# A sixteen-layer kernel on one core: scan states written in place in PSUM, and four edits in the local attention

## The chip, the cores and the metric

The kernel runs on one core of a Trainium2 chip. The metric is the device time of one execution in microseconds (us); of the kernel before there are three runs, 3802.67, 3805.45 and 3808.12 us, median 3805.45. The profiler took a further execution, of 3806.85 us, and the times of single instructions come from that one. A core has five engines that work side by side and meet through semaphores: TensorE (PE, with its weight loads as PEld), VectorE (DVE), ScalarE (ACT), GpSimd (POOL) and SyncE (SP, which issues most DMAs). Matmuls write PSUM; DVE and ACT can read and write PSUM and SBUF; in this kernel POOL works on SBUF alone.

## The reference, cut to what matters

Eight batches of 256 tokens with 128 channels pass through sixteen residual blocks. Two kinds of block are touched. The first is the selective scan (twice: `L0_attn_a`, `L2_attn_a`), here in the form of the first one:

```python
def step(h, inp):
    x_t, dt_t, B_t, C_t = inp
    A_bar = 1.0 + A[None] * dt_t[..., None]
    B_bar = B_t[:, None, :] * dt_t[..., None]
    h = A_bar * h + B_bar * x_t[..., None]
    y_t = jnp.sum(C_t[:, None, :] * h, axis=-1)
    return (h, y_t)
```

with 256 inner channels and 16 states to a channel. The second is the local attention (`L1_ffn`, run twice, with two layers in each run):

```python
h = shift_token(x)
q, k, v = jnp.split(h @ wqkv, 3, axis=-1)        # 8 heads of 64 channels
q = l2norm(q) * qs                               # t / clip(norm(t), 1e-12)
k = l2norm(k) * ksc
q, k = rotary_xpos(q, k)                         # x*cos*scale + rotate_half(x)*sin*scale
o = local_attention(q, k, v)                     # q scaled by 8; own and previous window of 64 tokens; softmax
x = x + o @ wo
...                                              # a gated feed-forward follows
```

The other blocks (mixtures of experts, linear attention, gated linear attention, latent, causal and block attention, slots) aren't changed in what they compute.

## The kernel before, in words

**Streams.** The eight batches are four streams of two batches. Every stream passes through the sixteen blocks in order; stream i may begin when stream i-1 has finished the first batch of its first block, so the streams run staggered, and at most times several of them, in different blocks, share the engines. Each stream owns two PSUM banks of 512 columns, `a` and `b`, and a scratch area in SBUF.

**The order of the work.** The code of a block is written as one generator for each engine, which yields the event that its next instruction waits for. A planner (`Core.run`) goes through all generators of all streams and always takes the step that can start first by its own tables of costs (classes `Tensor`, `Scalar`, `Vector`, `Pool`, `Sync`). The order in which it takes them is the order in which each engine executes them on the chip. So any change of a wait or of a cost moves instructions of all streams on all engines, also in blocks that are not edited. Where the planner expects PE to idle with a free bank, it puts in matmuls on constant data (`keep_clock`, `psum<-bf_masks 128x512` in the profile), whose results nobody reads. All operations of an engine pass through one helper, so one line of the profile stands for many places; they are told apart by shape and operands.

**The scan** (class `Scan`). For a batch there are 16 steps, one for each state n, over 2 x 256 columns (two halves of the channels, 256 tokens). POOL writes `h[n % 3]`, the input term, into SBUF (`bx`). ACT writes the decays into bank `b` in two instructions of 255 columns (`decay`). DVE runs the scan along the tokens from `b` and `h` into `h` in SBUF (`scanned`), and multiplies `h` by the row of C, from SBUF to SBUF (`cmul`). PE adds `h` into bank `a` by a matmul with the identity (`acc`). ACT's decays of step n wait for `scanned` of step n-1, since the scan reads bank `b`; POOL's next use of a buffer waits for `acc` three steps back. SP brings the rows of B and C. There are 4 streams x 2 batches x 16 steps in each of the two scan blocks, 256 steps in all.

**The local attention** (classes `Rotated`, `LocalUnit`, `LocalLayer`). For every stream, layer and batch (4 x 4 x 2 = 32 times) the 256 tokens are two tiles of 128, each with one PSUM bank. In a bank come, in a row, k, q and v: a projection, then for k and q the work of `Rotated`. For k: ACT squares the bank, DVE sums the squares by head (128x512 to 128x8), DVE clamps the sum (a `tensor_scalar` of 128x8), ACT takes the inverse norm (Ln, Exp), DVE multiplies the bank by it into `tmp`, DVE writes `tmp` (halves swapped) times the sines into `tok`, POOL writes `tmp` times the cosines, POOL adds the two, PE transposes the sum into the bank. For q: ACT copies the bank into `tmp`, then squares it; DVE multiplies `tmp` by the sines; POOL does the cosines after that; DVE sums squares; the inverse norm isn't multiplied into q but turned into a factor by a second `tensor_scalar` of 128x8, with which the scores are scaled. So 64 of k and 64 of q. v is projected in three pieces, from tokens 0 (128 of them), 64 (128) and 192 (64), so that the second tile's window of keys, 64 to 256, begins at partition 0 of a piece; ACT copies the first two out of PSUM, DVE the third (64x512). A `LocalUnit` (four heads of one tile) then makes scores, the mask and minimum in one DVE instruction (`L419`), the exponentials on ACT, the division on POOL, transposes of the probabilities on PE (for the second tile in pieces of 128 and 64 keys), and the product with v.

The names in the rows: `scratch` is the SBUF of all streams, `psum` their banks, `xpos` the tables of cosines and sines, `w_local` the weights of the local attention, `w_early` and `w_experts` other weight areas that also lend space, `bf_masks` constants.

## Time and profile before

| what | value |
|---|---|
| median of three runs | 3805.45 us (3802.67 to 3808.12) |
| profiled execution | 3806.85 us; its span 3805.6 us |
| PE, PEld busy | 3129.6 us (82%), 1858.3 us (49%) |
| DVE busy | 2524.3 us (66%) |
| ACT busy | 2213.6 us (58%) |
| POOL busy | 1438.9 us (38%) |
| mean granted clock of TensorE | 0.918 |
| the chain that ended last | PE 47%, DVE 20%, ACT 15%, issue 8%, POOL 4% |

The span is the time from the first to the last instruction of the program; 1.25 us of the execution's time lie around it. Busy shares are means over blocks with different limits, and a matmul's end is modelled, so a busy PE isn't PE at its peak. The chain is followed back from the last instruction, at each step to what released it. No engine holds the chain by itself: it goes from one to another with the block that is in hand.

In time the program divides like this: the first scan block runs from about 64 us to 503 us, together with the first experts of the earlier streams; the local attention's first instruction with the `xpos` tables stands at 933 us, its last at 2391 us; the second scan block runs from about 2120 us to 2717 us, while later streams are still in the local attention.

### The profile page before, as it was taken

To read this page: it belongs to the slowest core of one execution; us is meant where nothing else is said; L and a number is where in the kernel's file an instruction comes from. 1 tells how busy PE (TensorE), PEld (TensorE's weight loads), DVE (VectorE), ACT (ScalarE), POOL (GpSimd) and SP (SyncE) were. 2 spreads that over 40 slices of the span, in tenths; PEclk is the share of its full clock that TensorE was granted. 3 is DMA by queue.
4 is the path that set the end of the run, shared out by engine and by line. 5 is a ranking of instruction groups with operands and counts; after the bars stand their busy time and mean duration, and the time that the engine had idled before them with its cause. 6 is when DMAs were issued, how large, how long until landed. Compare 5 with 4: busy or idle time off the path is not lost.

```text
span 3805.6 us, 53017 instructions
## 1 busy us (share of the span) xinstructions
PE 3129.6 (82%) x18560; PEld 1858.3 (49%) x18672; DVE 2524.3 (66%) x6100; ACT 2213.6 (58%) x4826; POOL 1438.9 (38%) x1308
## 2 busy tenths in 40 slices
PE   3677889698888899988989867887877878888987
PEld 1235547463744554545455424653655646644434
DVE  3897984457478777767687798768743454566643
ACT  2545543532555676657666655674875736767853
POOL 1454563352443653313474475444322121121220
PEclk9888999899999999999999889997998978999986
DMA  6243323210400002020000121343334324242220
GB/s 227 90 127 117 96 73 112 78 47 14 123 6 1 1 1 59 22 71 20 30 19 1 45 89 59 119 140 113 107 93 123 89 76 132 77 101 53 49 49 6
DMA packets 216898, 271.98 MB, mean 71 GB/s; under 512 B 39544, under 2 KB 154936, under 8 KB 214584
## 3 DMA queue, kind: packets, MB, share of 16 engines
q1 hardware_dynamic: 192312, 191.11, 17.5%
q0 software_dynamic: 24320, 77.47, 6.6%
q8 instruction: 148, 2.42, 0.3%
q14 instruction: 118, 0.97, 0.1%
HBM read 217.02 MB, written 54.00 MB: 71 GB/s over the span
## 4 chain that ended last, share of the span: by engine, by line
PE 47%; DVE 20%; ACT 15%; issue 8%; POOL 4%; another core or an unknown queue 3%; DMA 1%; SPq 1%; DVEq 0%; POOLq 0%; ACTq 0%
PE psum L327 43%; ACT scratch L371 9%; DVE scratch L393 8%; ACT L363 5%; PE psum L343 4%; DVE scratch L406 4%; POOL scratch L461 3%; DVE scratch L415 2%; DVE scratch L402 2%; DVE scratch L398 1%; SPq L481 1%; ACT psum L371 1%; DVE scratch L419 1%; DVE scratch L411 1%
## 5 line engine op out<-in xcount | busy, mean ns | idle before, releaser
L371 ACT ACTIVATE scratch<-psum 128x512 f32<-128x512 f32 (+5 forms) x1780 | 834.6, 496 | 870.1 <-PE psum L327 641.5
L327 PE MATMUL psum<-scratch 128*32 128x128 f32 (+14 forms) x8016 | 955.0, 326 | 150.6 <-ACT scratch L371 52.6
L461 POOL TENSOR_TENSOR scratch<-scratch 128x512 f32<-128x512 f32 (+3 forms) x536 | 643.3, 1212 | 721.5 <-DVE scratch L423 244.9
L327 PEld LDWEIGHTS psum<-scratch 128*32 128x32 f32 (+9 forms) x8016 | 602.3, 149 | 513.5 <-issue 241.4
L327 PE MATMUL psum<-scratch,w_constants 128*128 128x512 f32 (+2 forms) x848 | 449.5, 626 | 148.3 <-DVE scratch L393 133.2
L371 ACT ACTIVATE scratch<-scratch 128x512 f32<-128x512 f32 (+8 forms) x856 | 396.4, 469 | 260.0 <-DVE scratch L393 171.9
L393 DVE TENSOR_TENSOR scratch<-scratch 128x512 f32<-128x512 f32 (+11 forms) x728 | 442.8, 615 | 68.6 <-ACT scratch L371 56.7
L363 ACT ACT_TABLE_LOAD x356 | 456.7, 1283 | 18.1 <-PE psum L327 9.1
L343 PE MATMUL psum<-w_constants,scratch 128*128 128x128 f32 (+2 forms) x1880 | 330.6, 299 | 89.6 <-POOL scratch L461 42.2
L406 DVE TENSOR_TENSOR_SCAN scratch<-psum,scratch 128x512 f32<-128x512 f32 (+1 forms) x320 | 349.4, 1103 | 49.6 <-ACT psum L371 23.2
L371 ACT ACTIVATE psum<-scratch 128x255 f32<-128x255 f32 (+1 forms) x528 | 224.1, 458 | 270.7 <-DVE scratch L406 256.3
L415 DVE TENSOR_REDUCE scratch<-psum 128x2 f32<-128x512 f32 (+2 forms) x336 | 224.4, 676 | 197.5 <-PE psum L327 148.6
L343 PEld LDWEIGHTS psum<-w_constants,scratch 128*128 128x128 f32 (+2 forms) x1880 | 227.7, 147 | 223.3 <-issue 69.4
L327 PE MATMUL psum<-scratch,w_early 128*128 128x512 f32 (+10 forms) x848 | 281.4, 467 | 60.1 <-DVE scratch L393 44.5
L327 PEld LDWEIGHTS psum<-scratch,w_constants 128*128 128x128 f32 x848 | 145.3, 206 | 311.2 <-DVE scratch L393 224.2
L467 POOL DMA_INDIRECT scratch<-L_experts_rows_dram,scratch x112 | 111.0, 991 | 491.4 <-PE psum L327 355.9
L461 POOL TENSOR_TENSOR scratch<-scratch,xpos 128x512 f32<-128x512 f32 x128 | 176.2, 1382 | 296.1 <-DVE scratch L393 277.5
L327 PE MATMUL psum<-w_local,scratch 128*128 128x512 f32 (+3 forms) x608 | 266.0, 549 | 22.7 <-ACT scratch L371 9.1
L327 PE MATMUL psum<-scratch,w_local 128*128 128x128 f32 (+5 forms) x1064 | 265.5, 384 | 15.9 <-ACT scratch L371 12.5
L393 DVE TENSOR_TENSOR scratch<-psum,scratch 128x512 f32<-128x512 f32 (+3 forms) x440 | 206.6, 476 | 104.6 <-ACT scratch L371 65.3
L393 DVE TENSOR_TENSOR scratch<-scratch,psum 128x384 f32<-128x384 f32 (+2 forms) x276 | 138.8, 508 | 141.0 <-PE psum L327 82.5
L327 PE MATMUL psum<-scratch,w_experts 128*128 128x128 f32 (+1 forms) x1296 | 186.6, 292 | 44.5 <-DVE scratch L402 19.2
(106 smaller groups left out, 4099.7 us busy)
## 6 DMA issues: line engine op xcount, KB each, us to landing
scratch<-b_and_c_out SPq DMA_DIRECT2D x256, 256.0 KB
slots_out<-scratch SPq DMA_DIRECT2D x112, 128.0 KB
q_stack<-scratch SPq DMA_DIRECT2D x72, 192.0 KB, 2.7
scratch<-q_out SPq DMA_DIRECT2D x96, 96.0 KB
scratch<-slots_in SPq DMA_DIRECT2D x16, 512.0 KB
q_out<-scratch SPq DMA_DIRECT2D x40, 192.0 KB, 2.6
scratch<-slots_in SPq DMA_DIRECT2D x16, 448.0 KB
scratch<-q_stack SPq DMA_DIRECT2D x24, 288.0 KB
```

Of the source, the lines that this page charges most:

```text
L327: return self.engine.matmul(out, lhsT, rhs, start=start, stop=stop, **kw)
L343: return self.engine.transpose(out, src, ident)
L363: self.engine.add_instruction(mybir.InstLoadActFuncSet(name=self.nc.get_next_instruction_name(), act_func_set_id=self.table))
L371: return self.engine.activation(out, src, function, **kw)
L393: return self.engine.tensor_tensor(out, a, b, op)
L398: return self.engine.tensor_scalar(out, src, *args)
L402: return self.engine.scalar_tensor_tensor(out, a, scalar, b, *args)
L406: return self.engine.tensor_tensor_scan(out, a, b, *args)
L411: return self.engine.tensor_copy(out, src)
L415: return self.engine.tensor_reduce(out, src, axis, op, **kw)
L461: return self.engine.tensor_tensor(out, a, b, op)
L467: return self.engine.indirect_dma_start(out, out_offset, src, in_offset)
```

## The change: what it does

Five edits go together.

- The scan writes its states over the decays, in bank `b` in PSUM, and no longer into `h`; the multiplication by C reads bank `b` and writes `h`. The decays of step n now wait for `cmul` of step n-1 (they waited for `scanned`).
- In `Rotated` for q the sines' product reads the projection's bank in PSUM and waits for ACT's squares (it read the copy in SBUF and waited for that copy); POOL's cosines wait for ACT's copy alone, and only the sum waits for the sines.
- The clamp: the sums of squares go into every second column of a 128x8x2 tile whose other columns hold 1e-24 (one memset a layer), and a `tensor_reduce` with maximum over the pairs gives the clamped sums. Both `tensor_scalar` of 128x8 go: the factor -8 moves into the tables for k, and the mask's sign turns.
- v is projected in two pieces of 128 tokens; ACT copies both. The second tile's probabilities are placed 64 columns further in their buffer, so that both transposes are of 128x128, and the product with the first piece uses partitions 64 to 127.
- The planner's costs change in three lines (`tensor_scalar` with pointers, `match_replace`, POOL's `tensor_tensor`); the first is shown below.

```diff
-    for name, s in (("q", scale), ("k", (f(1.0) / scale).astype(f))):
+    for name, s in (("q", scale), ("k", (f(-8.0) / scale).astype(f))):
...
-        out[f"band64_{t}"] = np.where((d >= 0) & (d <= 64), 0.0, NEG)
+        out[f"band64_{t}"] = np.where((d >= 0) & (d <= 64), 0.0, -NEG)
...
-        self.spend(66 + cols(out) / (1.92 if twice else 0.96), twice)
+        pointers = 60 * sum(not isinstance(a, float) and a is not None for a in args[:2])
+        self.spend(66 + pointers + cols(out) / (1.92 if twice else 0.96), twice)
...
-                    e.wait_ge(*(yield self["scanned", bt, n - 1]))
+                    e.wait_ge(*(yield self["cmul", bt, n - 1]))
...
-                e.tensor_tensor_scan(flat, self.b, flat, 0.0, ALU.mult, ALU.add).then_inc(*self.post("scanned", bt, n))
+                e.tensor_tensor_scan(self.b, self.b, flat, 0.0, ALU.mult, ALU.add).then_inc(*self.post("scanned", bt, n))
...
-                e.tensor_tensor(h, h, over(self.rings[r][:, 1:2, :], [P, D, T]), ALU.mult).then_inc(*self.post("cmul", bt, n))
+                e.tensor_tensor(h, self.B2, over(self.rings[r][:, 1:2, :], [P, D, T]), ALU.mult).then_inc(*self.post("cmul", bt, n))
...
+        e.wait_ge(*(yield b["squares", self.tag]))
+        if not self.is_k:
+            self.dve_sines(e, self.bank)
+        e.tensor_reduce(self.clamped[:, :, 0], heads(self.squares), AX, ALU.add).then_inc(*b.post("rope", "raw_squares", self.tag))
+        e.wait_ge(*(yield b["rope", "raw_squares", self.tag]))
+        e.tensor_reduce(self.ss, self.clamped, AX, ALU.max).then_inc(*b.post("rope", "sum_squares", self.tag))
         if self.is_k:
-            e.wait_ge(*(yield b["squares", self.tag]))
-            e.tensor_reduce(self.ss, heads(self.squares), AX, ALU.add).then_inc(*b.post("rope", "raw_squares", self.tag))
-            e.wait_ge(*(yield b["rope", "raw_squares", self.tag]))
-            e.tensor_scalar(self.ss, self.ss, 1e-24, None, ALU.max).then_inc(*b.post("rope", "sum_squares", self.tag))
...
-        else:
-            e.wait_ge(*(yield b["rope", "in_sbuf", self.tag]))
-            self.dve_sines(e)
-            e.wait_ge(*(yield b["squares", self.tag]))
-            e.tensor_reduce(self.ss, heads(self.squares), AX, ALU.add).then_inc(*b.post("rope", "sum_squares", self.tag))
-            e.wait_ge(*(yield b["rope", "inverse_norm", self.tag]))
-            e.tensor_scalar(self.ss, self.ss, -8.0, -8.0e12, ALU.mult, ALU.max).then_inc(*b.post("rope", "factor", self.tag))
...
-        e.wait_ge(*(yield b["squares", self.tag]))
-        e.wait_ge(*(yield b["rope", "sines", self.tag]))
+        e.wait_ge(*(yield b["rope", "sines" if self.is_k else "in_sbuf", self.tag]))
         e.tensor_tensor(heads(self.tmp), heads(self.tmp), over(self.cos_t, [P, H, HD]), ALU.mult).then_inc(*b.post("rope", "cosines", self.tag))
         e.wait_ge(*(yield b["rope", "cosines", self.tag]))
+        e.wait_ge(*(yield b["rope", "sines", self.tag]))
         e.tensor_tensor(self.tok, self.tok, self.tmp, ALU.add).then_inc(*b.post("rope", "rotated", self.tag))
...
-    CHUNKS = {0: [(0, P)], 1: [(1, P), (2, 64)]}
+    CHUNKS = {0: [(0, slice(0, P))], 1: [(0, slice(P // 2, P)), (1, slice(0, P))]}
...
-        for c, first, n in self.value_chunks(t):
-            t0 = bt * TOKENS + first
-            e.wait_ge(*(yield before))
-            e.matmul(bank[0:n, :], self.h[:, t0:t0 + n], self.w[f"wqkv{d}"][:, 2 * self.inner:3 * self.inner]).then_inc(*b.post("proj", "proj_v", d, bt, c))
-            before = b[self.value_key(bt, c)]
+        first = bt * TOKENS + t * P
+        e.wait_ge(*(yield b["q", d, bt, t]))
+        e.matmul(bank, self.h[:, first:first + P], self.w[f"wqkv{d}"][:, 2 * self.inner:3 * self.inner]).then_inc(*b.post("proj", "proj_v", d, bt, t))
...
-        for c, first, n in self.value_chunks(t):
-            if c == 2:
-                e.wait_ge(*(yield b["proj", "proj_v", d, bt, c]))
-                e.tensor_copy(self.v[0:n, c, :], bank[0:n, :]).then_inc(*b.post(*self.value_key(bt, c)))
```

What stands where in the engines' order is shown at three places, each of the kernel before and of the changed one. Names in brackets are the semaphores that an instruction waits for, with the engine that raises them at the end; lines of helpers move by one or two.

ACT at the first scan's beginning (stream 0 alone, steps 0 and 1; `128x255` are decays), before:

```order
L371 ACTIVATE scratch<-scratch 128x512 [waits softplus_act]
L371 ACTIVATE psum<-scratch 128x2 [waits dx_dve]
L371 ACTIVATE psum<-scratch 128x255 x2
L371 ACTIVATE psum<-scratch 128x255 [waits scanned_dve]
L371 ACTIVATE psum<-scratch 128x255
```

and in the changed kernel:

```order
L371 ACTIVATE scratch<-scratch 128x512 [waits softplus_act]
L371 ACTIVATE psum<-scratch 128x2 [waits dx_dve]
L371 ACTIVATE psum<-scratch 128x255 x2
L371 ACTIVATE psum<-scratch 128x255 [waits cmul_dve]
L371 ACTIVATE psum<-scratch 128x255
```

Nothing moved but the wait: the decays of step 1 stand behind the product with C of step 0 where they stood behind its scan.

DVE in the first scan block where stream 1 has joined stream 0 (`SCALAR_TENSOR_TENSOR` with `psum` is the scan, `TENSOR_TENSOR` the product with C; `rows_0_2` is the row of stream 0 in ring 2), before:

```order
L406 SCALAR_TENSOR_TENSOR scratch<-psum,scratch 128x512 [waits bx_pool]
L393 TENSOR_TENSOR scratch<-scratch 128x512 [waits rows_1_1,scanned_dve]
L406 SCALAR_TENSOR_TENSOR scratch<-psum,scratch 128x512 [waits decay_act]
L393 TENSOR_TENSOR scratch<-scratch 128x512 [waits rows_0_2,scanned_dve]
L406 SCALAR_TENSOR_TENSOR scratch<-psum,scratch 128x512 [waits bx_pool,decay_act]
L393 TENSOR_TENSOR scratch<-scratch 128x512 [waits rows_1_2,scanned_dve]
```

and in the changed kernel:

```order
L407 SCALAR_TENSOR_TENSOR psum<-psum,scratch 128x512 [waits bx_pool,decay_act]
L407 SCALAR_TENSOR_TENSOR psum<-psum,scratch 128x512 [waits decay_act]
L393 TENSOR_TENSOR scratch<-psum,scratch 128x512 [waits rows_0_3,scanned_dve]
L393 TENSOR_TENSOR scratch<-psum,scratch 128x512 [waits rows_1_2,scanned_dve]
L407 SCALAR_TENSOR_TENSOR psum<-psum,scratch 128x512 [waits bx_pool,decay_act] x2
```

One stream's scan and product alternated with the other's; now two scans follow each other, and then two products.

POOL at the first keys and queries of the local attention (`scratch,xpos` is a product with the cosines, `scratch 128x512` the sum; DMA rows belong to experts of other streams), before:

```order
L461 TENSOR_TENSOR scratch<-scratch,xpos 128x512 [waits rope_dve]
L461 TENSOR_TENSOR scratch<-scratch,xpos 128x512 [waits rope_dve,squares_act]
L467 DMA slots_in<-scratch 1920x128 [waits token_act,router_dve]
L467 DMA slots_in<-scratch 1920x128 x7
L467 DMA scratch<-L_experts_rows_dram,scratch 128x1028 [waits router_dve]
L461 TENSOR_TENSOR scratch<-scratch 128x512 [waits rope_pool] x2
```

and in the changed kernel:

```order
L463 TENSOR_TENSOR scratch<-scratch,xpos 128x512 [waits rope_dve] x2
L463 TENSOR_TENSOR scratch<-scratch 128x512 [waits rope_pool] x2
L463 TENSOR_TENSOR scratch<-scratch,xpos 128x512 [waits rope_act]
L463 TENSOR_TENSOR scratch<-scratch 128x512 [waits rope_dve,rope_pool]
L463 TENSOR_TENSOR scratch<-scratch,xpos 128x512 [waits rope_act]
```

The cosines of the queries wait for ACT's copy (`rope_act`) where all of them waited for DVE's sines (`rope_dve`), and the sum took over that wait.

Over the whole program the changed kernel issues 532 of the planner's clock-keeping matmuls where the one before issues 640, the 32 matmuls of the third piece of v go, and 288 transposes that gave 64 rows give 128.

## Rows read from the trace of the kernel before

**Rows 1.** The page: the chain's shares of the span by engine.
```profile
PE 47%; DVE 20%; ACT 15%; issue 8%; POOL 4%; another core or an unknown queue 3%; DMA 1%; SPq 1%; DVEq 0%; POOLq 0%; ACTq 0%
```
**Rows 2.** Windows: length, busy us of PE, PEld, DVE, ACT, POOL; clock; DMA.
```profile
60.00:510.00 450.00, 338.09 (x1266) 181.41 (x1278) 387.23 (x547) 228.79 (x447) 231.55 (x186) 0.89 0.34 104
930.00:2120.00 1190.00, 1053.45 (x6495) 608.43 (x6511) 851.09 (x2436) 743.08 (x2087) 533.35 (x511) 0.94 0.11 30
2120.00:2720.00 600.00, 480.65 (x2255) 272.52 (x2268) 491.26 (x910) 372.13 (x792) 300.75 (x247) 0.91 0.33 99
```
**Rows 3.** Chain of waits, same three windows: shares by line.
```profile
by line: issue 24.7%; PE psum L327 18.9%; DVE scratch L406 17.4%; DVE scratch L393 14.4%; DVE scratch L402 5.6%; ACT scratch L371 4.0%; ACT psum L371 2.9%; ACT L363 2.9%; POOL scratch L461 2.3%; POOL slots_in L467 1.9%; DMA scratch<-b_and_c
...
by line: PE psum L327 52.8%; PE psum L343 8.7%; ACT scratch L371 6.5%; DVE scratch L393 6.3%; POOL scratch L461 5.3%; DVE scratch L415 3.6%; DVE scratch L419 2.2%; issue 2.0%; DVE w_early L419 2.0%; DVE scratch L411 1.7%; DVE scratch L406 1
...
by line: PE psum L327 31.8%; issue 16.4%; DVE scratch L393 8.9%; ACT scratch L371 7.0%; ACT L363 6.4%; DVE scratch L406 5.5%; POOL scratch L461 5.0%; DVE scratch L402 3.5%; ACT psum L371 3.2%; DVE scratch L415 2.2%; PE psum L343 1.7%; POOL 
```
**Rows 4.** Groups by shape, 60 to 510 us: count, busy us, mean ns.
```profile
L393 DVE TENSOR_TENSOR scratch<-scratch 128x512 f32<-128x512 f32 x142 | 140.5, 995 | 3.3 <-ACT scratch L371 2.0 <-issue 0.3
```
**Rows 5.** The same group, 2120 to 2720 us.
```profile
L393 DVE TENSOR_TENSOR scratch<-scratch 128x512 f32<-128x512 f32 x144 | 129.3, 901 | 2.2 <-ACT scratch L371 1.2
```
**Rows 6.** Timeline, stream 0 alone: start, duration, engine, instruction, idle before.
```profile
72.53 0.87 ACT L371 ACTIVATE psum<-scratch 128x255 f32<-128x255 f32 x2 [1.29 <-DVE scratch L406]
72.53 0.69 DVE L393 TENSOR_TENSOR scratch<-scratch 128x512 f32<-128x512 f32 x1
73.43 1.22 DVE L406 TENSOR_TENSOR_SCAN scratch<-psum,scratch 128x512 f32<-128x512 f32 x1 [0.21 <-ACT psum L371]
74.55 1.26 POOL L461 TENSOR_TENSOR scratch<-scratch 128x512 f32<-128x512 f32 x1 [0.21 <-DMA scratch<-b_and_c_out]
74.69 1.67 DVE L393 TENSOR_TENSOR scratch<-scratch 128x512 f32<-128x512 f32 x1
```
**Rows 7.** Timeline, streams 0 and 1 together in their scans.
```profile
149.12 1.21 DVE L406 TENSOR_TENSOR_SCAN scratch<-psum,scratch 128x512 f32<-128x512 f32 x1
153.89 0.66 DVE L393 TENSOR_TENSOR scratch<-scratch 128x512 f32<-128x512 f32 x1
161.40 1.21 DVE L406 TENSOR_TENSOR_SCAN scratch<-psum,scratch 128x512 f32<-128x512 f32 x1
```
**Rows 8.** Window of L406 alone: scans in pairs; the clock after the count.
```profile
117.00:170.00 53.00, 31.41 (x26) 0.81 0.40 126
```
**Rows 9.** Groups by shape, whole span: what goes, and stand-ins.
```profile
L393 DVE TENSOR_TENSOR scratch<-scratch,xpos 128x512 f32<-128x512 f32 x128 | 121.5, 955 | 29.9 <-ACT scratch L371 29.6
L461 POOL TENSOR_TENSOR scratch<-scratch,xpos 128x512 f32<-128x512 f32 x128 | 176.2, 1382 | 296.1 <-DVE scratch L393 277.5 <-DVE scratch L398 10.1 <-ACT scratch L371 6.9
L398 DVE TENSOR_SCALAR scratch<-scratch 128x8 f32<-128x8 f32 x136 | 54.0, 402 | 9.2 <-ACT scratch L371 8.5
L415 DVE TENSOR_REDUCE scratch<-scratch 128x4 f32<-128x32 f32 x104 | 16.7, 179 | 10.2 <-ACT scratch L371 9.5
L393 DVE TENSOR_TENSOR scratch<-psum,scratch 128x512 f32<-128x512 f32 x224 | 150.9, 683 | 75.5 <-ACT scratch L371 39.1 <-PE psum L327 21.3 <-remote 13.1
L411 DVE COPY scratch<-psum 64x512 f32<-64x512 f32 x32 | 21.6, 676 | 14.1 <-PE psum L327 14.1
L327 PE MATMUL psum<-w_local,scratch 128*64 128x512 f32 x64 | 35.2, 632 | 0.9 <-ACT scratch L371 0.8
L343 PE MATMUL psum<-w_constants,scratch 128*128 128x128 f32 x1608 | 301.5, 300 | 75.5 <-POOL scratch L461 42.2 <-ACT scratch L371 10.3 <-DVE scratch L393 9.6
L343 PE MATMUL psum<-w_constants,scratch 128*64 128x128 f32 x160 | 38.6, 296 | 0.0
L327 PE MATMUL psum<-bf_masks 128*128 128x512 bf16 x528 | 169.3, 410 | 9.4 <-DVE scratch L393 3.1 <-issue 1.6 <-ACT scratch L371 1.4
```
**Rows 10.** Timeline, local attention: a clamp, and transposes that wait.
```profile
1250.22 1.25 DVE L398 TENSOR_SCALAR scratch<-scratch 128x8 f32<-128x8 f32 x1
1250.28 1.12 PE L343 MATMUL psum<-w_constants,scratch 128*128 128x128 f32 x4 [2.83 <-POOL scratch L461]
```

53 lines of the change are left out of this document (25 added, 28 removed).

## The prediction

> **What bounds the kernel now.** I read the chain's shares first: PE holds 47% of the span, DVE 20%, ACT 15% [rows 1]; no engine is the bound throughout, so an edit is worth what its own stage makes of it. Then the windows of the three stages that the change touches [rows 2]. In the first scan block DVE is busy 387 of 450 us, in the local attention PE 1053 of 1190, in the second scan block DVE and PE share it (491 and 481 of 600). Then the chain inside those windows [rows 3], to turn busy time into time that counts. In the first scan block DVE's three largest lines hold 17.4 + 14.4 + 5.6 = 37.4%, 168 us, so 0.43 of DVE's busy time lies on the chain. In the local attention PE holds 61.5%, 732 us, 0.69 of its busy time; DVE's five lines 15.8%, 188 us, 0.22; POOL 5.3%, 63 us, 0.12. In the second scan block DVE's four lines hold 20.1%, 121 us, 0.25. A microsecond taken from an engine in a stage is counted at that share. This is a choice: it is too little where the streams queue behind one engine, too much where a wait of equal length stands beside it.
>
> **Scans, the gain.** The product with C is to be read as two populations. Uncontended it takes 0.66 to 0.69 us [rows 6, 7], but its mean is 0.995 us in the first block and 0.901 in the second [rows 4, 5]; row 74.69 shows why, a product of 1.67 us that started while POOL's product of 74.55, two SBUF inputs too, was running [rows 6]. The 224 products of the same shape that read PSUM and SBUF have a mean of 0.683 us [rows 9]; I take that for all 256. First block: 128 x (0.995 - 0.683) = 39.9 us, at 0.43 it is 17. Second: 128 x (0.901 - 0.683) = 27.9 us, at 0.25 it is 7. The groups hold 14 and 16 other products, so this is an estimate by the mean. Gain 24 us, between 0 (if only waits shrink that others fill) and 68.
>
> **Scans, the price.** Decays of the next step began when the scan ended, at the same time as the product (both at 72.53, [rows 6]). Now they come after the product: where one stream is alone a step grows from 2.16 us (72.53 to 74.69) by 0.68. The 16 steps of stream 0's first batch have no other stream beside them: +11 us. Behind the waiting decays on ACT stands nothing that could run there, and DVE and PE wait for them. With two streams, 7 steps took 12.28 us (149.12 to 161.40, [rows 7]), 1.75 each, DVE without a gap. The new order runs scan, scan, product, product; the first stream's decays of 0.87 us have only the second one's product of 0.66 to hide under, and with 0.1 us of release some 0.31 us a pair stay open: 0.16 a step, 26 such steps [rows 8], +4. In the rest of the first block 86 steps are spread over 340 us among experts. The decays' line has 2.9% of the chain there, 13 us [rows 3], about what the 16 lonely steps make by themselves (16 x 0.87); so I count 0, with 86 x 0.68 = 59 as the upper end. In the second block it has 3.2%, 19 us, of 128 x 0.87 = 111: 0.17. So 128 x 0.68 x 0.17 = +15, between 0 and 87. A scan that writes PSUM doesn't occur before. The difference that the memory makes for a product is 0.02 us (0.683 against 0.66), a whole decay instruction that writes PSUM takes 0.44 (0.87 for two): between 0 and 0.44 for each of 256; I take 0.02, by the nearest row on DVE itself, at the shares above +2 (upper end 128 x 0.44 x (0.43 + 0.25) = 38). Scans together: -24 + 11 + 4 + 15 + 2 = +8 us.
>
> What PSUM costs DVE has a rule that speaks against this edit and the next: the Trainium skill, VectorE: DVE Perf Modes, in the section on the TRN2 errata, gives 58 cycles of overhead to a VectorE instruction from SBUF and 120 to one from PSUM. By it (an estimate from that page) each of the 256 + 64 instructions that change over would lose 65 ns, 21 us of DVE, some 7 at the shares; the rows here show 0.02 us.
>
> **Values.** The third piece's projection goes, 32 matmuls of 64 rows in two passes each, 35.2 us of PE [rows 9]: at 0.69, 24 us. Its copy on DVE goes, 32 x 0.676 = 21.6 us: at 0.22, 5. ACT copies two pieces as before. 288 transposes that gave 64 rows give 128: 300 against 296 ns [rows 9], 288 x 0.004, +1. The end points are 0 and 57 us.
>
> **Clamp.** Two `tensor_scalar` of 128x8 for a pair of k and q, 128 in all, mean 0.402 us, make way for 128 reductions; the nearest is 128x4 from 128x32 with 0.179 us: 128 x 0.223 = 28.5 us, at 0.22 it is 6. Row 1250.22 shows one of the dear ones, 1.25 us, with PE idle for 2.83 us beside it until POOL's sum was there [rows 10]; such places make 28 the other end.
>
> **Sines of q.** From SBUF 0.955 us, from PSUM by the stand-in 0.683: 64 x 0.272 = 17.4 us, at 0.22 it is 4. POOL waited 277.5 us in all for those sines before its cosines [rows 9]. For q it now starts at ACT's copy: 64 x 0.955 = 61 us earlier in the sum, at POOL's 0.12 it is 7, between 0 (the bank's next step then waits for the inverse norm) and 61. The sines themselves come after ACT's squares, one ACT instruction later; the cosines of 1.26 us cover that. Less contention on POOL, 128 x (1.382 - 1.26) = 15.6 us, at 0.12 it is 2. The memset of 16 columns a layer is nothing.
>
> Local attention together: -24 - 5 + 1 - 6 - 4 - 7 - 2 = -47 us.
>
> **The planner.** 108 clock keepers fewer; 528 in the trace cover 169.3 us, 0.32 each: 35 us of PE. They stand where the planner expects waits, so I count 5, between 0 and 0.69 x 35 = 24. The new order of everything else has no row; I count 0 and allow 20 to either side.
>
> Sum: +8 - 47 - 5 = -44. Against the profiled execution of 3806.85 us that is 3762.85; the median of the runs is 1.4 lower, so **3761 us**. This kernel can be told from no change beyond about 0.2%, 8 us.
>
> **Rivals.** *More than that* (a queue in every stage): with PE busy 1053 of 1190 us every microsecond of PE counts, 35 of values and 35 of keepers, and in the first scan block 0.86 of DVE's 39.9, while the decays stay hidden but for the 15 us of streams 0 and 1. 70 + 34 + 7 + 5 + 6 - 15 = 107: **3698 us**. For it speaks how full PE is, against it that the chain leaves PE 39% of that window.
>
> *No change*: more of the decays come into the open, 0.3 of the 214 steps beside the first 42, 44 us instead of 15, and the new order loses 15: **3805 us**. For it speaks that the decays have 2.9% and 3.2% of the chain in the two blocks already, with the shorter wait [rows 3]; against it that in the second block PE's line has 31.8%, which the wait doesn't touch.
>
> *Slower*: the decays' wait for the product. The place is both scan blocks, the price 0.68 us for each of 256 steps, 175 us if all are open; it outweighs the 24 + 47 + 5 of gains from a share of 0.43. At 0.6 it is 105 - 76 = +29: **3834 us**. For it speaks that DVE, with 387 of 450 us, must find other streams' work just then and that the new order pairs the scans instead of alternating them; against it that in the second block four streams in different blocks feed DVE.
>
> *The clock*: 0.94 in the local attention, 0.89 to 0.91 in the scan blocks [rows 2] and 0.81 where two streams scan [rows 8], a mix of the two levels of 1.2 and 2.4 GHz, lower where PE does less. With fewer keepers the local attention might fall to 0.90; 732 us of PE on the chain by 0.94/0.90 is +32: **3793 us**. The Trainium skill, TensorE: Matmul & The Clock Gate, section on the HAM clock gate, says that activity lifts the throttle; by that rule taking idle-time matmuls away lowers the clock, and before has no stretch without them to show it.
>
> That the change wouldn't do what it says is not among them: the three places in the order show the new waits.
>
> **How the numbers follow.** Forecast 0.52, more 0.17, no change 0.12, slower 0.14, clock 0.05. The likeliest one's own range, with 20 us for the order and half of the open ends, is 3725 to 3795. To hold 8 in 10 the range goes over into both neighbours: 3700 to 3825. Faster by over 0.2% are the forecast but for its upper rim, the larger gain and most of the clock's case, 0.72; within 0.2% most of no change and that rim, 0.10; slower 0.18, with what of no change and of a bad order lies above.
>
> **What would show it.** Right: products from PSUM with a mean near 0.69 us; steps of about 2.85 us in stream 0's first batch; the two-stream stretch near 1.9 us a step; `psum<-w_local 128*64` gone; the window of the local attention shorter by some 45 us, that of the scan blocks by nothing. Wrong: a scan into PSUM that differs from 1.21 us by over 0.1; POOL's cosines of q still waiting for DVE; the scan blocks longer by over 40 us in sum; or gains in stages that no edit touches, which would be the order.

## The result, and the profile after

The changed kernel takes **3629.76 us** (median of eight runs, 3620.67 to 3636.65); the kernel before, run beside it, 3806.78 us (eight runs). The ratio is 0.9527, interval 0.9511 to 0.9544. That is 177 us less between the medians (180 by the ratio, which isn't the quotient of the two medians) where 44 were forecast, and below the range of 3700 to 3825. The profiled execution took 3627.49 us. The direction is as forecast; the size is four times as large, so the question is where the other 130 us come from.

First the page of the changed kernel: its span, and busy time with share and count by engine.

```profile
span 3626.2 us, 52665 instructions
...
PE 3027.2 (83%) x18394; PEld 1827.3 (50%) x18500; DVE 2383.2 (66%) x6084; ACT 2202.3 (61%) x4827; POOL 1393.6 (38%) x1308
```

DVE is busy 141 us less than before, PE 102, POOL 45. The count of matmuls is 106 below that of weight loads: so many matmuls left no record, all of them clock keepers (426 of 532 are recorded).

To place the time I cut the program at four instants that both traces show: the start of the 128th of the 256 scans (end of the first scan block: 519 us in the kernel before, where the text ahead has 503, and 527 in the changed one), the first of POOL's products with the tables `xpos` (start of the local attention), the start of the 129th scan, and the start of the last. Windows of the changed kernel at these cuts: length; busy us of PE, PEld, DVE, ACT, POOL; granted clock; share and GB/s of DMA.

```profile
60.00:530.00 470.00, 368.34 (x1469) 203.11 (x1479) 365.20 (x621) 237.50 (x465) 241.62 (x207) 0.92 0.36 108
530.00:889.00 359.00, 319.56 (x1907) 228.41 (x1912) 204.14 (x483) 162.11 (x239) 155.96 (x155) 0.95 0.27 80
889.00:1950.00 1061.00, 949.48 (x6030) 551.18 (x6054) 771.19 (x2364) 733.74 (x2032) 487.65 (x480) 0.97 0.10 29
1950.00:2498.00 548.00, 448.72 (x2190) 260.60 (x2200) 454.40 (x914) 375.26 (x818) 286.31 (x253) 0.95 0.32 98
2498.00:3626.00 1128.00, 930.40 (x6792) 579.54 (x6845) 584.58 (x1692) 683.30 (x1262) 221.84 (x211) 0.89 0.30 80
```

The windows of before that answer to the first, the second and the last of these; its third and fourth are those of [rows 2] within a few us.

```profile
60.00:530.00 470.00, 356.32 (x1341) 191.39 (x1355) 406.41 (x590) 238.95 (x462) 244.18 (x197) 0.89 0.33 101
530.00:934.00 404.00, 343.09 (x1941) 237.03 (x1948) 224.70 (x535) 167.36 (x246) 149.25 (x150) 0.93 0.22 66
2716.00:3805.00 1089.00, 892.17 (x6553) 548.27 (x6611) 554.26 (x1639) 686.13 (x1236) 211.71 (x202) 0.89 0.29 78
```

Up to 530 us DVE does more instructions in less time (621 in 365 us against 590 in 406). The stretch between the block and the local attention, in which no edit stands, is 45 us shorter in these windows (52 from the block's own end, which comes 8 later); the local attention up to the second scans 126 (1187 to 1061); the second scan block 47 (595 to 548); the tail, in which no edit stands either, is 40 longer. The sum is -178. The stretches don't hold the same work, since streams overlap: the changed kernel has 6030 matmuls in the third, the kernel before some 6490 [rows 2], and in the tail 6792 against 6553. So part of the 126, and of the 40, is work that was put off; a stretch tells where time stands, not what an edit gained there.

Next, groups by shape over the whole span: count, busy us, mean ns, then idle time before them. The first line is the scan before, the others are of the changed kernel.

```profile
L406 DVE TENSOR_TENSOR_SCAN scratch<-psum,scratch 128x512 f32<-128x512 f32 x256 | 309.2, 1211 | 44.1 <-ACT psum L371 23.2 <-POOL scratch L461 18.6 <-issue 1.5
L463 POOL TENSOR_TENSOR scratch<-scratch 128x512 f32<-128x512 f32 x384 | 492.1, 1294 | 342.0 <-PE psum L327 201.2 <-DVE scratch L393 122.6 <-DVE scratch L416 6.0
L393 DVE TENSOR_TENSOR scratch<-psum,scratch 128x512 f32<-128x512 f32 x480 | 321.1, 682 | 73.0 <-ACT scratch L371 43.0 <-PE psum L327 15.8 <-remote 9.1
L407 DVE TENSOR_TENSOR_SCAN psum<-psum,scratch 128x512 f32<-128x512 f32 x256 | 309.4, 1222 | 76.6 <-ACT psum L371 58.4 <-POOL scratch L463 8.8 <-issue 8.1
L463 POOL TENSOR_TENSOR scratch<-scratch,xpos 128x512 f32<-128x512 f32 x128 | 170.4, 1338 | 177.1 <-DVE scratch L393 123.3 <-ACT scratch L371 53.8
L327 PE MATMUL psum<-bf_masks 128*128 128x512 bf16 x426 | 149.2, 440 | 19.7 <-DVE scratch L420 6.8 <-DVE scratch L393 6.7 <-issue 3.4
L393 DVE TENSOR_TENSOR scratch<-psum,xpos 128x512 f32<-128x512 f32 x64 | 43.8, 685 | 29.0 <-ACT scratch L371 21.8 <-ACT w_early L371 6.9
L416 DVE TENSOR_REDUCE scratch<-scratch 128x8 f32<-128x16 f32 x128 | 20.1, 159 | 1.0
```

The single durations came out near the forecast. The products with C are now among the 480 that read PSUM, mean 682 ns (forecast 683). The scan into PSUM takes 1222 ns, 11 more than into SBUF (forecast 20). The sines of q take 685, the reductions that clamp 159 (179 taken). POOL waits 177 us ahead of its products with the tables where it was 296 [rows 9]; those products themselves fell from 1382 ns to 1338, not to the 1260 that the sum took. The Trainium skill, VectorE: DVE Perf Modes, in the section on the TRN2 errata, gives PSUM the dearer fixed cost, 120 cycles to 58. By it, an estimate from that page, products and sines would have gone from 0.66 us to some 0.72; this trace doesn't agree, with 0.682 and 0.685.

The decays' wait lengthens the steps as forecast. Timeline of the changed kernel, stream 0 alone in its scans: start, duration, engine, instruction, idle before.

```profile
65.88 1.23 DVE L407 TENSOR_TENSOR_SCAN psum<-psum,scratch 128x512 f32<-128x512 f32 x1 [0.94 <-ACT psum L371]
67.14 0.69 DVE L393 TENSOR_TENSOR scratch<-psum,scratch 128x512 f32<-128x512 f32 x1
67.22 1.26 POOL L463 TENSOR_TENSOR scratch<-scratch 128x512 f32<-128x512 f32 x1 [1.89 <-PE psum L327]
67.87 0.87 ACT L371 ACTIVATE psum<-scratch 128x255 f32<-128x255 f32 x2 [2.02 <-DVE scratch L393]
68.77 1.23 DVE L407 TENSOR_TENSOR_SCAN psum<-psum,scratch 128x512 f32<-128x512 f32 x1 [0.94 <-ACT psum L371]
```

Scan, product, decays and the next scan follow one another: a step is 2.89 us (65.88 to 68.77; forecast 2.85). The product of 67.14 runs beside POOL's of 67.22 and still takes 0.69; a product like that of 74.69 with its 1.67 us [rows 6] is gone. Two streams in their scans:

```profile
165.94 2.35 DVE L407 TENSOR_TENSOR_SCAN psum<-psum,scratch 128x512 f32<-128x512 f32 x2 [0.34 <-ACT psum L371]
168.20 1.27 DVE L393 TENSOR_TENSOR scratch<-psum,scratch 128x512 f32<-128x512 f32 x2
168.90 1.67 ACT L371 ACTIVATE psum<-scratch 128x255 f32<-128x255 f32 x4 [2.20 <-DVE scratch L393]
169.81 2.35 DVE L407 TENSOR_TENSOR_SCAN psum<-psum,scratch 128x512 f32<-128x512 f32 x2 [0.34 <-ACT psum L371]
```

Scan, scan, product, product, and DVE idle for 0.34 us a pair: 3.87 us, 1.93 a step (forecast 1.9). Over all 256 scans DVE idles 58.4 us until decays are there, against 23.2 before (lines of L407 and L406 above): 35 more, of 175 if every step's wait were open. So most steps that the prediction worked out from rows stand. The rest is either what a microsecond of DVE is worth, or the new order, or both. The experiments go after these.

### The profile page after: what moved, and what is told of

The parts are those of the page before. It is cut to its first block and busy times, and to the rows that moved or that the text cites. A ratio compares the mean times of both kernels' runs of the same rounds, so it can differ in the third digit from the quotient of the medians.

```text
span 3626.2 us, 52665 instructions
## 1 busy us (share of the span) xinstructions
PE 3027.2 (83%) x18394; PEld 1827.3 (50%) x18500; DVE 2383.2 (66%) x6084; ACT 2202.3 (61%) x4827; POOL 1393.6 (38%) x1308
## 5 line engine op out<-in xcount | busy, mean ns | idle before, releaser
L371 ACT ACTIVATE scratch<-psum 128x512 f32<-128x512 f32 (+6 forms) x1780 | 827.8, 496 | 820.6 <-PE psum L327 580.8
L327 PE MATMUL psum<-scratch 128*128 128x128 f32 (+19 forms) x8016 | 940.9, 324 | 112.4 <-ACT scratch L371 45.7
L463 POOL TENSOR_TENSOR scratch<-scratch 128x512 f32<-128x512 f32 (+3 forms) x536 | 614.1, 1161 | 701.2 <-DVE scratch L424 215.5
L393 DVE TENSOR_TENSOR scratch<-psum,scratch 128x512 f32<-128x512 f32 (+2 forms) x696 | 376.6, 552 | 117.7 <-ACT scratch L371 80.9
L343 PE MATMUL psum<-w_constants,scratch 128*128 128x128 f32 (+2 forms) x1880 | 320.1, 292 | 66.0 <-ACT scratch L371 26.4
L407 DVE TENSOR_TENSOR_SCAN psum<-psum,scratch 128x512 f32<-128x512 f32 x256 | 309.4, 1222 | 76.6 <-ACT psum L371 58.4
L327 PE MATMUL psum<-scratch,w_early 128*128 128x512 f32 (+11 forms) x848 | 273.1, 456 | 54.1 <-DVE scratch L393 38.6
L327 PE MATMUL psum<-scratch,w_local 128*128 128x128 f32 (+6 forms) x1064 | 265.4, 384 | 13.2 <-ACT scratch L371 8.5
L393 DVE TENSOR_TENSOR scratch<-scratch 128x32 f32<-128x32 f32 (+13 forms) x472 | 199.5, 428 | 62.1 <-ACT scratch L371 52.3
L463 POOL TENSOR_TENSOR scratch<-scratch,xpos 128x512 f32<-128x512 f32 x128 | 170.4, 1338 | 177.1 <-DVE scratch L393 123.3
L327 PE MATMUL psum<-w_local,scratch 128*128 128x512 f32 (+2 forms) x544 | 219.8, 515 | 14.6 <-DVE scratch L412 7.0
```

What stands on the lines that cost most here:

```text
L327: return self.engine.matmul(out, lhsT, rhs, start=start, stop=stop, **kw)
L343: return self.engine.transpose(out, src, ident)
L371: return self.engine.activation(out, src, function, **kw)
L393: return self.engine.tensor_tensor(out, a, b, op)
L407: return self.engine.tensor_tensor_scan(out, a, b, *args)
L463: return self.engine.tensor_tensor(out, a, b, op)
```

## The experiments

Ratios are to the kernel before, run beside each on the same chip, with 95% intervals. A gap in us between two kernels is the difference of their ratios times 3806.78 us; the medians alone give up to 16 us less, and where it matters both are told.

### The parts alone, and the costs alone

Only the three lines of the scan, in the kernel before:

```diff
-                    e.wait_ge(*(yield self["scanned", bt, n - 1]))
+                    e.wait_ge(*(yield self["cmul", bt, n - 1]))
-                e.tensor_tensor_scan(flat, self.b, flat, ...)
+                e.tensor_tensor_scan(self.b, self.b, flat, ...)
-                e.tensor_tensor(h, h, over(self.rings[r]...), ALU.mult)
+                e.tensor_tensor(h, self.B2, over(self.rings[r]...), ALU.mult)
```

> The kernel before with the scan edit alone (states over the decays, product from PSUM), old costs. My sum in the prediction: +8, 3815 us. Theory P: 3720 to 3760 us, since the second scan block ended 48 us sooner after it began. Theory C: 3800 to 3825. Theory N: 3740 to 3850.

Measured: 3788.30 us, ratio 0.9971 (0.9949 to 0.9992).

Only the edits in the local attention (values, clamp, sines, with the signs of tables and masks that belong to them), with the costs and the scan of before. The diff is that of the change without its costs and the three lines above.

> The kernel before with the edits of the local attention alone (sines from PSUM, clamp by pairs, values in two pieces), scans and costs as before. My sum in the prediction: -47, 3760 us. Theory P: 3690 to 3730 us. Theory C: 3750 to 3770. Theory N: 3700 to 3810.

Measured: 3793.75 us, 0.9983 (0.9963 to 1.0004).

Only the planner's costs, in the kernel before:

```diff
+        pointers = 60 * sum(not isinstance(a, float) and a is not None for a in args[:2])
-        self.spend(66 + cols(out) / (1.92 if twice else 0.96), twice)
+        self.spend(66 + pointers + cols(out) / (1.92 if twice else 0.96), twice)
-        self.spend(60 + cols(out) / 0.96)
+        self.spend(126 + cols(out) / 0.96)
...
+        self.free = max(self.free, self.port.free["dve"]) + (142 + 1.67 * cols(out) if one_stream else 2.385 * cols(out))
```

> The kernel before with only the planner's three cost lines of the changed kernel; no instruction is added or removed but clock keepers. Theory P: 3795 to 3815 us, no change. Theory C: 3670 to 3720 us, some 100 us faster by order alone. Theory N: 3740 to 3850.

Measured: 3812.47 us, 1.0039 (1.0025 to 1.0052), a little slower.

All edits with the costs of before (the diff above turned round, in the changed kernel):

> The changed kernel with the planner's three cost lines as before; all edits of the scans and the local attention stay. Theory P (the parts are worth more than I counted, since each engine's freed time is passed on through the queues): 3630 to 3660 us, nearly all of the gain stays. Theory C (the corrected costs gave the planner a better order, and that is what went beyond my sum): 3740 to 3780 us, my forecast. Theory N (any new plan moves the time by tens of us, whatever its reason): anything between 3600 and 3780, and the other three runs don't add up with this one.

Measured: 3686.02 us, 0.9703 (0.9677 to 0.9730).

Scan alone -0.3%, local alone -0.2%, costs alone +0.4%, but all edits without the costs -3.0% and with them -4.7%. Parts don't add up here. Either they help one another, or each of these kernels has drawn its own order of the whole program, and the order scatters the time by as much as the parts are worth.

### How much the order alone moves the time

`Vector` has a number `LAG` of 33 (ns), by which the planner lets DVE see an event later than it happens. One unit more or less is no real change of anything; it only makes the planner break near ties in another way, and so gives another order of the same instructions (but for clock keepers, 571 with 34 in the changed kernel, 532 with 33, and for ACT's table loads, which follow the order: 365 and 357).

```diff
-    LAG, DRAIN = 33, 80
+    LAG, DRAIN = 34, 80
```

The kernel before with 34, then with 32:

> The kernel before with DVE's lag in the planner 34 ns for 33, nothing else. Theory S (each plan's time scatters by some 1 to 2% whatever the reason, so one pair of plans says little of the edits): 3740 to 3870 us, away from 3800 by tens of us. Theory F (the plan of before was an unlucky one, the changed kernel's a lucky one, and the edits are worth 110 to 130 us by themselves): 3740 to 3780.

Measured: 3836.02 us, 1.0057 (1.0035 to 1.0079).

> The kernel before with DVE's lag 32 ns. Theory S: 3740 to 3870. Theory F: 3740 to 3780.

Measured: 3812.74 us, 1.0011 (0.9988 to 1.0034).

The changed kernel with 34, then with 32:

> The changed kernel with one number of the planner moved by 1 ns (DVE's lag behind a semaphore, 34 for 33): no instruction is another, only the order differs, over the whole program. Theories P and C: 3610 to 3645 us, within 0.5% of the changed kernel. Theory N: a change of tens of us either way, 3580 to 3740.

Measured: 3680.60 us, 0.9693 (0.9675 to 0.9711).

> The changed kernel with DVE's lag 32 ns. Theory S: 3570 to 3740, as many plans below 3627 as above. Theory F: 3650 to 3690, as lag 34 gave.

Measured: 3681.01 us, 0.9669 (0.9638 to 0.9701). A unit of `LAG` to either side takes back 63 and 54 us of the gain (51 by the medians, both).

The scan edit alone with 34 and with 32:

> The scan edit alone in another plan (DVE's lag 34 ns, old costs). Theory A (the two groups of edits add up, and single plans scatter by about 0.5 to 1.5%): the scan edit's plans lie around a mean of -60 us, so 3720 to 3770 here. Theory I (the groups need each other: one alone gives 10 us, both 130): 3775 to 3815, as the first plan of it.

Measured: 3750.34 us, 0.9852 (0.9813 to 0.9891).

> The scan edit alone, DVE's lag 32 ns. Theory A: 3720 to 3770. Theory I: 3775 to 3815.

Measured: 3762.20 us, 0.9881 (0.9843 to 0.9920).

The local edits alone with 34 and with 32:

> The edits of the local attention alone in another plan (DVE's lag 34 ns, old costs). Theory A: 3720 to 3765, mean -65 us. Theory I: 3775 to 3815.

Measured: 3757.51 us, 0.9872 (0.9833 to 0.9911).

> The edits of the local attention alone, DVE's lag 32 ns. Theory A: 3720 to 3765. Theory I: 3775 to 3815.

Measured: 3778.06 us, 0.9931 (0.9908 to 0.9955).

All edits with the costs of before, with 34 and with 35 (32 gave no result here):

> All edits of scans and local attention with the old planner costs, DVE's lag 34 ns. So far (ratios to the kernel before): its own plans 1.000, 1.006, 1.001; the scan edit alone 0.997, 0.985, 0.988; the local edits alone 0.998, 0.987, 0.993; all edits with new costs 0.953, 0.969, 0.967. Theory A (the groups add up, the rest is the new costs): the sum of the two means, 0.981, so 0.975 to 0.988, 3710 to 3760 us. Theory I (the groups together give more than their sum): 0.960 to 0.972, 3650 to 3700 us, as the first plan of it (0.970).

Measured: 3680.80 us, 0.9675 (0.9642 to 0.9709).

> All edits of scans and local attention with the old planner costs, DVE's lag 35 ns: one more plan beside the two at 0.970 and 0.968. Theory A: 0.975 to 0.988, 3710 to 3760 us. Theory I: 0.960 to 0.972, 3650 to 3700 us.

Measured: 3678.30 us, 0.9654 (0.9619 to 0.9689).

Together, ratios by kernel, each column one order:

| kernel | orders | mean |
|---|---|---|
| before | 1.0000, 1.0057, 1.0011 | 1.0023 |
| scan edit | 0.9971, 0.9852, 0.9881 | 0.9901 |
| local edits | 0.9983, 0.9872, 0.9931 | 0.9929 |
| all edits, costs of before | 0.9703, 0.9675, 0.9654 | 0.9677 |
| all edits, new costs | **0.9527**, 0.9693, 0.9669 | 0.9630 |

Orders of one and the same kernel lie up to 1.7% apart, 63 us. So a single build says little of an edit worth 1%. In the means, the scan edit is worth -1.2% (0.9901/1.0023, -46 us), the local edits -0.9% (-36), all edits -3.5% (0.9677/1.0023, -132). With three orders each the first two are hardly clear of nothing (standard errors of 15 and 14 us); the third is. The new costs show no gain of their own: the other two orders under them average 0.9681, those under the old costs 0.9677, and alone they made the kernel before 0.4% slower. With the change's own order their mean is 0.9630, 0.5% lower with a standard error as large, so three orders don't exclude a small gain. The order that the change happened to get is 1.5% (58 us) faster than the mean of the five others with all edits, 0.9679, which lie within 0.5% of one another. The kernel before, too, is the fastest of its four builds (the fourth is that with the new costs, 1.0039).

Of the theories in the expectations, N and S (a new order alone moves the time by tens of us) are borne out, and C (the new costs made the gain) finds no support. Of A and I the parts alone came out in A's ranges in three of their four orders, all edits together in I's both times, so neither fits alone.

Where that order gains can be seen at the same instants (us, from the profiled execution of each):

| kernel | first block ends | to first table product | to second scans | second scans | tail |
|---|---|---|---|---|---|
| before | 519 | 414 | 1187 | 595 | 1089 |
| before, `LAG` 34 and 32 | 517, 514 | 421, 414 | 1140, 1148 | 611, 578 | 1152, 1151 |
| before, new costs | 544 | 388 | 1155 | 593 | 1135 |
| scan edit, three orders | 531 to 533 | 369 to 384 | 1114 to 1180 | 468 to 595 | 1137 to 1202 |
| local edits, three orders | 513 to 524 | 403 to 420 | 1069 to 1203 | 510 to 588 | 1144 to 1219 |
| all edits, five other orders | 527 to 534 | 372 to 384 | 1094 to 1121 | 453 to 544 | 1112 to 1191 |
| the change | 527 | 362 | 1061 | 547 | 1129 |

The row that gives the third instant and the end of the local attention, of the change and of the same with `LAG` 34 (POOL's products with the tables: ns min/median/max, first and last start in us):

```profile
L463 POOL TENSOR_TENSOR scratch<-scratch,xpos x128: 1257/1274/1732, 888.9 to 2143.4; 128x512 f32<-128x512 f32 x128
```
```profile
L463 POOL TENSOR_TENSOR scratch<-scratch,xpos x128: 1255/1273/1741, 908.1 to 2163.8; 128x512 f32<-128x512 f32 x128
```

All nine orders with the scan edit have the unedited stretch behind the first block at 362 to 384 us, six of the seven without it at 403 to 421; the seventh, with the new costs, at 388, behind a block that ends at 544. The first table product stands at 889 to 918 us with the edit and at 916 to 945 without it. So the scan edit's gain comes out after the block. The order of the change is ahead by 10 to 22 us there and by 32 to 60 up to the second scans, and gives some back after that; but it also has fewer matmuls in that stretch, 6030 against 6248 with `LAG` 34. What in the order does this was not found. It isn't ACT's table loads: the change has 357, the five others 344 to 392. The granted clock goes with it: 0.925 in the mean of the change's executions, 0.909 to 0.921 in the five others, and the 17968 matmuls that aren't keepers are busy 2907 us in its profile against 2933 to 2962, 25 to 55 us less. Whether the clock makes the order faster, or an order with fewer waits keeps the clock up, no run shows. The column of the local edits is a warning too: with the first `LAG` their last table product starts 142 us earlier than before (2251 against 2393) and the program ends no sooner; the tail is 77 us longer. The kernel before is another: its own stretch up to the second scans is the longest of its four, its tail the shortest.

### One edit at a time in the order of the change

To see what an edit is worth without a new draw, these four keep the planner's numbers for every step as the change has them, so all other instructions keep their order.

The scan writes SBUF and the product reads SBUF again, at the planner's prices for PSUM:

```diff
+    def scan_to(self, place, out, a, b, *args):
+        self.spend(34 + 2.17 * cols(out), in_sbuf(a, b))
+        return self.engine.tensor_tensor_scan(place, a, b, *args)
+    def product_of(self, place, out, a, b, op):
+        self.spend(65 + cols(out) / 0.96, in_sbuf(a, b))
+        return self.engine.tensor_tensor(out, place, b, op)
...
-                e.tensor_tensor_scan(self.b, self.b, flat, 0.0, ...)
+                e.scan_to(flat, self.b, self.b, flat, 0.0, ...)
-                e.tensor_tensor(h, self.B2, over(self.rings[r]...), ALU.mult)
+                e.product_of(h, h, self.B2, over(self.rings[r]...), ALU.mult)
```

> The changed kernel with its order of instructions and all its waits unchanged, but the scans write their states to SBUF again and the products with C read them there, from two SBUF inputs. Only the kind of the 512 instructions is undone. My sum: the products' 68 us of waiting for POOL come back at the shares 0.43 and 0.25, +24 us, 3655. Theory P (queues pass every microsecond on): +60 us, 3690. Theory N (the order does it): 0 to +25.

Measured: 3680.45 us, 0.9692 (0.9673 to 0.9711). Against the change that is +1.65%, 63 us (give or take 10); 51 between the medians and 53 between the two profiled executions. Its groups (L415 is the product, L411 the scan, L471 POOL's products):

```profile
L415 DVE TENSOR_TENSOR scratch<-scratch 128x512 f32<-128x512 f32 x256 | 239.6, 943 | 1.9
L411 DVE TENSOR_TENSOR_SCAN scratch<-psum,scratch 128x512 f32<-128x512 f32 x256 | 306.9, 1211 | 76.4 <-ACT psum L371 61.2 <-POOL scratch L471 14.5 <-DVE scratch L403 0.3
L471 POOL TENSOR_TENSOR scratch<-scratch 128x512 f32<-128x512 f32 x384 | 512.5, 1346 | 366.9 <-PE psum L327 224.5 <-DVE scratch L393 126.4 <-DVE scratch L424 6.0
```

And its windows at the same instants:

```profile
60.00:565.00 505.00, 378.25 (x1451) 204.26 (x1452) 400.56 (x615) 238.27 (x465) 256.80 (x207) 0.85 0.33 101
565.00:924.00 359.00, 320.12 (x1935) 229.43 (x1934) 206.34 (x487) 161.73 (x240) 156.56 (x155) 0.95 0.28 81
924.00:1983.00 1059.00, 958.71 (x6066) 553.77 (x6067) 772.87 (x2366) 734.77 (x2033) 489.28 (x481) 0.97 0.10 29
1983.00:2559.00 576.00, 458.83 (x2186) 262.82 (x2185) 486.20 (x912) 374.65 (x815) 300.02 (x252) 0.93 0.31 93
2559.00:3679.00 1120.00, 939.70 (x6854) 577.11 (x6853) 584.59 (x1694) 683.61 (x1263) 221.51 (x211) 0.89 0.30 80
```

The product takes 943 ns instead of 682, and POOL's products beside it 1346 instead of 1294. The Trainium skill, SBUF — State Buffer, section on who interferes with whom, says that only the ports which VectorE shares with GpSimd contend, and as an exclusive lock. That both engines are slower, and only when the product has two SBUF inputs, agrees with it. What it costs is read from the windows: DVE is busy 35.4 us more in the first block, and the block ends 38 us later (565 for 527); in the second it is busy 31.8 us more, and the block is 28 longer (576 for 548). The stretch behind the first block and the local attention keep their length within 4 us, and the tail is 8 shorter. The clock of the first block falls too, 0.92 to 0.85, while PE is busy 378 of 505 us where it was 368 of 470. DVE's added time alone is about what the block grows by, but the lower clock and POOL's slower products weren't taken apart from it. So 67 us that DVE loses in the scan blocks move the end by 51 to 63, 0.8 to 0.9 of a microsecond for each, not 0.43 or 0.25.

The third piece of values, projected again ahead of v into the same bank, not charged to the planner; the projection behind it overwrites it:

```diff
+        if t:
+            e.engine.matmul(bank[0:64, :], self.h[:, first:first + 64], self.w[f"wqkv{d}"][...], start=True, stop=True)
```

> The changed kernel with its order unchanged and one more projection of 64 rows ahead of the second piece of v in each of the 32 places, into the bank that the projection behind it fills: the 35 us of PE that the change took away are there again, their copy on DVE is not. My sum: at 0.69, +24 us, 3654. Theory P: +30 to +40 us, 3665. Theory N: +10 to +25.

Measured: 3651.43 us, 0.9596 (0.9571 to 0.9622): +26 us (give or take 12). Its matmuls, and its window from the first table product to the second scans:

```profile
L2681 PE MATMUL psum<-w_local,scratch 128*64 128x512 f32 x64 | 34.2, 615 | 3.6 <-DVE scratch L412 3.2
```
```profile
884.00:1975.00 1091.00, 985.34 (x6110) 556.25 (x6108) 770.55 (x2364) 735.51 (x2033) 487.62 (x480) 0.97 0.10 28
```

34.2 us of PE make this window 30 us longer than that of the change (1061). Over the whole program 26 remain, near the 24 forecast; 35 (all of it) isn't excluded.

The clamp as an instruction on 128x8 with a constant, at the planner's price of the reduction:

```diff
+    def clamp(self, out, pairs):
+        self.spend(65 + cols(pairs) / 0.96)
+        return self.engine.tensor_scalar(out, pairs[:, :, 0], 1e-24, None, ALU.max)
...
-        e.tensor_reduce(self.ss, self.clamped, AX, ALU.max).then_inc(...)
+        e.clamp(self.ss, self.clamped).then_inc(...)
```

> The changed kernel with its order and waits unchanged, but the 128 small reductions that clamp are tensor_scalar again, as the clamp of k was before. My sum: 28 us of DVE at 0.22, +6 us, 3636. Theory P: +25 to +30 us, 3657. Theory N: 0 to +8.

Measured: 3627.71 us, 0.9564 (0.9530 to 0.9599): +0.37%, 14 us, give or take 15, and 2 us less than the change between the medians. Its group:

```profile
L411 DVE TENSOR_SCALAR scratch<-scratch 128x8 f32<-128x8 f32 x128 | 51.4, 404 | 1.0
```

404 ns against the reduction's 159 is 31 us of DVE. That is not told from no change. Whether none of the 31 us or most of it counts in the local attention this run can't tell; the 6 forecast lie inside.

No clock keepers: the planner counts them, but no such matmul is issued. Nothing reads their results.

```diff
-        self.matmul(bank, moving[:, 0:P], moving)
+        n = cols(bank)
+        self.spend(bank, moving, max(n / 2.4, P / 2.0) + 5, 1)
```

> The changed kernel with its order unchanged, but the 532 clock-keeping matmuls are left out (their results are read by nobody); the planner still believes in them. My rival on the clock: without them the granted clock falls, 3650 to 3700 us. The other view, that they stand in the way of PE's work: 3590 to 3615 us. Theories S and F say nothing on it.

Measured: 3693.59 us, 0.9703 (0.9671 to 0.9735): +1.76%, 67 us (give or take 14), 64 between the medians. The profiled execution is the fastest of the five, 47 us above that of the change, so its windows show less of it. Its page and its windows at the same instants:

```profile
PE 3013.0 (82%) x17968; PEld 1829.1 (50%) x17968; DVE 2378.9 (65%) x6084; ACT 2205.9 (60%) x4827; POOL 1394.2 (38%) x1308
```
```profile
60.00:529.00 469.00, 357.66 (x1361) 197.81 (x1362) 361.61 (x614) 236.56 (x464) 240.04 (x207) 0.87 0.36 107
529.00:887.00 358.00, 316.34 (x1916) 227.93 (x1915) 206.32 (x487) 162.09 (x241) 157.60 (x155) 0.95 0.28 81
887.00:1965.00 1078.00, 953.01 (x5973) 552.42 (x5970) 769.61 (x2366) 735.94 (x2033) 489.01 (x481) 0.94 0.10 28
1965.00:2515.00 550.00, 439.26 (x2112) 259.06 (x2109) 452.26 (x912) 374.53 (x816) 286.32 (x252) 0.92 0.34 98
2515.00:3673.00 1158.00, 936.43 (x6602) 587.61 (x6600) 584.91 (x1694) 686.35 (x1263) 220.98 (x211) 0.82 0.30 78
```

Without the keepers the clock falls from 0.92 to 0.87 in the first block, 0.97 to 0.94 in the local attention, 0.89 to 0.82 in the tail. The scan blocks keep their length within 4 us of the change's. The local attention is 17 us longer, the tail 30. PE's busy time barely falls although 149 us of recorded keepers went (3027.2 to 3013.0): the other 17968 matmuls are busy 106 us more, 3013 where they were 2907 (keepers overlap them by 29). That agrees with the Trainium skill, TensorE: Matmul & The Clock Gate, section on the HAM clock gate, by which activity releases the throttle. The keepers are worth some 67 us to this kernel. Though the change has 108 fewer, its clock isn't lower: 0.931 in the profiled execution, against 0.918 before.

## Why the prediction was wrong, step by step

The forecast against what the runs showed, in us:

| term | forecast | shown |
|---|---|---|
| scan edit | +8 | -46 (mean of three orders, standard error 15) |
| local edits | -47 | -36 (mean of three orders, standard error 14) |
| all edits together beyond that sum | 0 | -50 (standard error 20) |
| 108 fewer clock keepers | -5 | not apart; inside the rows below and above |
| before's own order, against the mean of three | not in the sum | +9 |
| the order of the change, against the five others | 0, allowed 20 | -58 |

That makes -181, against -180 measured (4.73% of 3806.78). The rows are differences of the same ratios, so that they add up is no test of them; and the last one rests on taking the five others for what the edits give without luck.

**The price of DVE in the scan blocks** is the step that failed first: "A microsecond taken from an engine in a stage is counted at that share", 0.43 and 0.25. The product's gain in ns was right (0.99 and 0.90 to 0.68), and 24 us was the sum by the shares; in a fixed order it is 51 to 63, near the upper bound of 68. The text named this case itself ("too little where the streams queue behind one engine"). DVE's own row said that it is that case: 387 of 450 us busy [rows 2]. The chain's shares count a microsecond only where DVE is last in the one chain that was followed. An engine that runs a fixed order with few gaps passes a delay on to all that stands behind it; that this is why the shares were too low is argued, not shown.

**The price of the decays' wait** was sized right where rows gave it (2.89 for 2.85, 1.93 for 1.9). As DVE's idle time until decays are there it is 35 us where 30 were counted: in the first block 29.4 us for 2.9, 26 more where 11 + 4 were counted, in the second 29.0 for 20.4, 9 more where 15 were. What it cost the program wasn't measured: no run takes the wait back in a fixed order. With 51 to 63 for 24 the scan term would be -19 to -31, and the mean of three orders shows -46, with a standard error of 15.

**The local attention** was about right as a whole, within its error, and the values' 24 against 26. The clamp, the sines and POOL's earlier start were not settled one by one. The window named for it was to be 45 us shorter and is 126, for the reasons of order and of moved work told above.

**The keepers.** Fewer of them were taken for a gain of 5. All 532 gone cost some 67 us, so by what the runs show the sign is doubtful; what 108 are worth was not measured.

**The order**, "I count 0 and allow 20 to either side", failed in its width: orders scatter over 0.5 to 1.7%, and the change has a favourable one, which is luck as far as the runs show: it holds 58 us of the gain. No view of the profile before could give its sign; its width could have been guessed only from other orders of the same kernel.

**Adding the parts**: the sum treats every edit as if it met the same path. All edits together give 1.3% more than the product of both parts, 2.5 standard errors of three orders each. It may be that PE's time counts fully only once DVE's is gone, and the other way round; no run shows that, and it stays open.

**The rivals.** "More than that" was the nearest, for the right reason in the first block (0.86 of DVE's time) and not far enough: it left the second block at its share and the order at nothing. "Slower" and "no change" fell: DVE's added idle time until decays is 35 us of 175, a share of 0.2 of all steps, short of the 0.43 from which "slower" decides and below the 59 us (11, 4 and 44) that "no change" counts. "The clock" had a real mechanism, some 67 us when all keepers go, but the clock of the change did not fall. The sign of the order that was named, gains in stages that no edit touches, misleads here: the stretch behind the first block is shorter in all nine orders with the scan edit.

## What to carry to other kernels

Price an engine's time by how full its queue is in that stage, not only by its share of one chain: here DVE was busy 0.78 and 0.83 of the two stages, and a microsecond of it was worth 0.8 to 0.9, two to three times its share. Where a planner orders the whole program, build the kernel in three or four neutral orders before and after, and compare means: a single pair can be off by more than the edit. And look for a gain behind its stage too: the scan's came out in the unedited stretch after it. Count the instructions in a stretch before calling it faster, since work can have moved to another.

## What the runs showed of the chip that was not expected

A VectorE product with two inputs in SBUF, beside GpSimd's products, takes 943 ns in the mean, and 682 with one input in PSUM; in a fixed order that is 51 to 63 us of this kernel. A scan that writes its result over its input in PSUM takes 1222 ns, 11 more than into SBUF. A reduction of pairs (128x8 from 128x16) takes 159 ns where the clamp by a constant on 128x8 takes 404 in the same place. The 532 constant-data matmuls, of which 149 us are recorded, save 106 us of slower matmuls and some 67 of the program.
